# Fourteen sixteenths of a 4 MB weight load moved to the start of the cross stage's last unit, and a VectorE split moved ahead of a division

**Profiler page.** How to read it: one execution, slowest core, us unless ns; L and a number is a source line. 1 busy time by engine, 2 the same in 40 slices (tenths; PEclk the granted TensorE clock), 3 DMA queues, 4 the chain that set the end, 5 groups by cost and what they waited for, 6 DMA issues and landing times.

```text
span 1670.0 us, 37711 instructions
## 1 busy us (share of the span) xinstructions
PE 1604.1 (96%) x15500; PEld 1340.4 (80%) x15500; DVE 1139.2 (68%) x1556; ACT 635.6 (38%) x1593; POOL 229.3 (14%) x300
## 2 busy tenths in 40 slices
PE   5899999999999999969999999999799999999999
PEld 4678888888888887758888889888688888888887
DVE  3677777777777777856787777877686446555633
ACT  2555555555555555545222223222222222122221
POOL 1000000001111111311211112121122102202200
PEclk9999999999999999989999999999899999999999
DMA  6144444444444445463112121122212112211100
GB/s 228 39 113 116 115 113 113 113 115 118 116 116 113 113 114 139 145 236 96 46 51 63 38 69 44 50 63 77 58 51 69 58 26 76 63 57 31 51 26 26
DMA packets 120304, 144.61 MB, mean 87 GB/s; under 512 B 11936, under 2 KB 85792, under 8 KB 118944
## 3 DMA queue, kind: packets, MB, share of 16 engines
q1 hardware_dynamic: 120080, 139.32, 29.2%
q10 hardware_dynamic: 144, 4.19, 0.7%
HBM read 67.97 MB, written 25.17 MB: 56 GB/s over the span
## 4 chain that ended last, share of the span: by engine, by line
PE 87%; DVE 7%; DMA 2%; ACT 1%; issue 1%; SPq 1%; POOL 0%; DVEq 0%; ACTq 0%
PE project L348 49%; PE project L1351 14%; PE scores L1831 3%; PE scores L1829 3%; PE project L1831 3%; PE project L1829 3%; PE scores L775 3%; PE attended_t L794 2%; PE project L1460 2%; PE attended_t L1481 1%; DMA cross_probs_t<-cross_scores_probs 1%; PE scores L544 1%; SPq L634 1%; DVE cross_row_max L1088 1%; DVE self_at_lo L1661 1%
## 5 line engine op out<-in xcount | busy, mean ns | idle before, releaser
L1351 PE MATMUL project<-ff_xt,w_ternary 128*128 128x512 f32 x1024 | 253.1, 389 | 0.0
L1351 PEld LDWEIGHTS project<-ff_xt,w_ternary 128*128 128x128 f32 x1024 | 192.0, 188 | 39.8
L1361 ACT ACTIVATE hidden<-project,b_sb 128x512 f32<-128x512 f32 x128 | 88.2, 689 | 339.3 <-PE project L1351 339.3
L959 ACT ACTIVATE cross_scores_probs<-cross_scores_probs,exp_bias,logit_scale 128x128 f32<-128x128 f32 x256 | 123.0, 482 | 139.1 <-DVE exp_bias L1093 139.1
L348 PE MATMUL project<-self_xt_hi,self_w_hi 128*128 128x256 f32 x512 | 149.2, 291 | 2.4 <-DVE self_w_lo L408 2.4
L348 PE MATMUL project<-self_xt_lo,self_w_hi 128*128 128x256 f32 x512 | 146.2, 285 | 0.0
L348 PE MATMUL project<-self_xt_hi,self_w_lo 128*128 128x256 f32 x512 | 146.0, 285 | 0.0
L959 ACT ACTIVATE cross_probs<-cross_scores,exp_bias,logit_scale 128x128 f32<-128x128 f32 x256 | 122.8, 484 | 4.5 <-DVE exp_bias L1093 4.5
L348 PE MATMUL project<-ctx_hi,cross_w_hi 128*128 128x512 f32 x256 | 105.6, 412 | 15.8 <-DVE ctx_lo L1118 15.8
L348 PE MATMUL project<-cross_w_hi,ctx_hi 128*128 128x512 f32 x256 | 105.5, 412 | 0.0
L348 PEld LDWEIGHTS project<-self_xt_hi,self_w_hi 128*128 128x128 f32 x512 | 99.4, 194 | 4.9 <-issue 2.9
(11 more groups left out here) (172 smaller groups left out, 3994.9 us busy)
## 6 DMA issues: line engine op xcount, KB each, us to landing
ctx_raw<-in_ctx SPq DMA_DIRECT2D x64, 256.0 KB, 3.8
cross_probs_t<-cross_scores_probs SPq DMA_DIRECT2D x128, 128.0 KB, 2.6
cross_probs_t<-cross_scores SPq DMA_DIRECT2D x128, 128.0 KB, 2.7
cross_xt_raw<-in_x_t SPq DMA_DIRECT2D x64, 128.0 KB, 2.5
cross_x<-in_x SPq DMA_DIRECT2D x32, 256.0 KB, 3.2
x<-cross_x SPq DMA_DIRECT2D x32, 256.0 KB, 2.8
self_x<-x SPq DMA_DIRECT2D x32, 256.0 KB, 2.8
self_x_norm<-self_blocks_t SPq DMA_DIRECT2D x64, 128.0 KB, 2.7
```

The source lines that it names most:

```text
L959: last = nc.scalar.activation(c_p[buf][:, cols], c_s[buf][:, cols], ACT.Exp, bias=exp_bias[:, buf, g:g + 1], scale=logit_scale[:, parity(u ...
L1351: last = nc.tensor.matmul(PJ[m % 2][:], w1_q[:, c, cols], x_t[parity(v)][:, c].rearrange("p n a r -> p (n a r)"), start=(c == 0 and x_t is ...
L1361: nc.scalar.activation(h_raw[:, m % 2, :], PJ[m % 2][:], ACT.Relu, bias=b1_sb[:, m:m + 1]).then_inc(h_relu, 1)
```

**Old kernel.**

| | before |
|---|---|
| median of 3 executions | 1671.69 us (1671.13 to 1671.87) |
| profiled execution | 1671.81 us, span 1670.0 us |
| PE busy | 1604.1 us, 96% of the span |
| DVE busy | 1139.2 us, 68% |
| ACT busy | 635.6 us, 38% |
| chain that ended last | PE 87%, DVE 7%, DMA 2% |
| one of a gather's four transfers (128 KB), issue to landing, median | 2.6 us |
| PE busy in 712 to 722 us of the span | 1.14 us |

**Task.**

```python
def reference(x, ctx_1024, mask_1x1xSxS2_bk1, ...):
    x = x + _L0_xattn_ref(_layernorm(x, axis=-1), ctx_1024, ctx_1024, mask_1x1xSxS2_bk1, ...)
    x = x + _L0_attn_ref(_layernorm(x, axis=-1), ...)
    x = x + _L0_ffn_ref(_layernorm(x, axis=-1), L0_ffn_W1, L0_ffn_b1, L0_ffn_W2, L0_ffn_b2)
    return x

def _L0_xattn_ref(Q, K, V, mask, W_Q, W_K, W_V, W_O):
    q, k, v = split(Q @ W_Q.T), split(K @ W_K.T), split(V @ W_V.T)
    e = jnp.einsum('bhqd,bhkd->bhqk', q, k) / jnp.sqrt(jnp.float32(D_K))
    w = jax.nn.softmax(jnp.where(mask, -jnp.inf, e), axis=-1)
    a = jnp.einsum('bhqk,bhkd->bhqd', w, v)
    return heads(a) @ W_O.T

def _L0_ffn_ref(x, W1, b1, W2, b2):
    def _quantize(W):
        gamma = jnp.mean(jnp.abs(W))
        return jnp.clip(jnp.round(W / (gamma + EPS)), -1.0, 1.0)
    h = jax.nn.relu(jnp.einsum('bsd,fd->bsf', x, _quantize(W1)) + b1)
    return jnp.einsum('bsf,df->bsd', h, _quantize(W2)) + b2
```

**Modification.** The load of `w1` is cut in two. Columns of 14 of its 16 parts (512 columns each, 3.67 MB) are loaded from ScalarE's queue behind the copy of K0 of the last unit; the other two parts (0.5 MB) stay at the old place, behind the exponentials of quarter 3. The reader of `w1` waits for both. On VectorE, `a_lo(u, 0)`, which makes the lo part of the attended values of tile 0, stands in the last unit before the division of quarter 2 and no longer behind its block transposes.

```diff
+        W1_EARLY = 14
...
                 exponentials(u, 0)
                 self_w_hi(e, 0)
                 self_qk_out(u, "K0")
+                e.dma_start(w_raw[:, 0, 0:W1_EARLY].rearrange("p k n -> p (k n)"),
+                            w1[:, 0:512 * W1_EARLY]).then_inc(fw_in[0], 16)
                 exponentials(u, 1)
...
                 e.wait_ge(C.stored[0], 16 * K.nt * K.units // 2)
-                e.dma_start(w_raw[:, 0].rearrange("p k n -> p (k n)"), w1).then_inc(fw_in[0], 16)
+                e.dma_start(w_raw[:, 0, W1_EARLY:FC].rearrange("p k n -> p (k n)"),
+                            w1[:, 512 * W1_EARLY:]).then_inc(fw_in[0], 16)
...
                 maxima(u, 3)
+                if K.nt == 2:
+                    a_lo(u, 0)
                 divide(u, 2)
                 probs_blocks(u, 2)
-                if K.nt == 2:
-                    a_lo(u, 0)
                 self_values_out(u, 0)
...
                 if first == 0:
-                    e.wait_ge(fw_in[w], 16)
+                    e.wait_ge(fw_in[w], (32, 16)[w])
```

**Effect.** Change in run time: -0.35%.

| | before | after |
|---|---|---|
| median | 1671.69 us (7 runs, 1670.44 to 1672.93) | 1665.65 us (7 runs, 1664.93 to 1666.75) |
| profiled execution | 1671.81 us, span 1670.0 us | 1665.29 us, span 1663.5 us |

The ratio is 0.9965 with a 95% interval of 0.9953 to 0.9976: faster by 0.35%, that is 5.9 us, between 4.0 and 7.9.

The account below looks back on a forecast made before the run. TensorE bounds the kernel, waiting for the third gather: issued at 710.1 + 6.4 + 0.65 = 717.1, landed at 719.8 against 721.9, leaving about 2 us of the 9. Expected 1669.5 us, range 1663.5 to 1673.0.

Parts of the forecast that it names:

- The low end of the range: Last unit: 1663.5 us, standing for a first gather that slips through beside w1.
- the third gather is set free: End of the cross stage: with 14/16 of w1 moved away, the third gather would land some 9 us earlier.
- the first gather becomes the price: Last unit: the first gather, beside the early part of w1, lands at about 701.2 and not at 693.
- the moment of issue: ScalarE's queue: early part of w1 issued behind the key copy at about 687.9, landed about 12.1 us later.
- VectorE's slip: Third mask addition starts near 701.3, not 694.9; everything to the third gather shifts about 6.4 us, plus 0.65 for the split.
- TensorE's clock: Output projection starts sooner with the early split, then only waits longer for the gather; clock falls again only if the wait returns.
- The way to a slower kernel: First gather lands only near 704, VectorE slips 9 to 10 us: about 1674 us; slower by over 0.2% given 0.13.

**Why the prediction was right, and where its sum was off.**

**The main cause.** Before, 4 MB of w1 were in flight when the last unit's third gather was issued, and TensorE waited 8.9 us for that gather. With 14 of 16 parts loaded earlier, the gather took 3.28 us from its last piece in place of 11.61: 8.33 us won. Two things paid for it: VectorE's third mask addition came 3.15 us later, as it waited 3.09 us for the unit's first gather, next to which the early part now travels, and 0.59 us went to the split placed ahead of the division; 0.67 us of the 3.15 came back on VectorE's way from there. Together the third gather was issued 3.08 us later. 8.33 - 3.08 = 5.25 us, and the trace has TensorE's attended values 5.24 us earlier, counted from the start of the unit. The time fell by 6.0 us (4.0 to 7.9). With the load alone in two parts, and the split where it was, the kernel took 1664.74 us against 1671.11; with the split alone moved it took 1670.76 us against the same 1671.11. So the load is the cause, and the split is no part of the gain.

**How much of it was luck.** The time lies in the stated range of 1663.5 to 1673.0, but that range is wide: 2.2 us of gain were forecast and 6.0 came, and the outcome that came, faster by over 0.2%, had been given 0.32, against 0.55 for a change within 0.2%. The low end of the range was kept for a first gather that slips through beside the load. It did not slip through: it landed 1.3 us behind the load. The time came near that end because the load was issued earlier than forecast.

**Right: the third gather is set free.** I forecast that it would land some 9 us sooner after its issue; it was 8.33, for the gather took 3.28 us and not 2.7. The two late parts did not hold it: they had landed at about 711.4, before its last piece was issued at 711.84. What cost the 0.6 us stays open. The sum also set the gather's landing (719.8) against TensorE's start before (721.9), where the gather had landed at 721.74; that is 0.14 us.

**Right: the first gather becomes the price.** The forecast was that a gather beside the load lands with it, and that VectorE, which must not overwrite the gather's source, waits. With the load issued 10.2 us after the unit's first mask addition, 0.9 us later than the forecast had it, VectorE waited 6.93 us and the kernel took 1668.37 us, against the 6.4 us and 1669.5 us forecast; TensorE's attended values came 2.8 us earlier than before the change, against the 2 us forecast. With only 7 parts early the wait was gone. The Trainium skill, "DMA: Bandwidth & Descriptors", section "Queues, rings and completion order", says that each DMA engine takes turns between the queues it has work for, a packet at a time; the traces agree in so far as a gather of four 128 KB pieces on SyncE's queue, 2.6 to 2.8 us each when alone, is held by a load on ScalarE's queue: its last piece landed 0.8 to 1.3 us behind the load of 14 or 16 parts in every kernel. When the load was issued 2.0 us earlier, its other pieces landed 1.5 to 2.3 us ahead of it, so a piece does not simply wait for the load's end.

**Mis-sized: the moment of issue.** The prediction put the early part's issue behind ScalarE's key copy, at about 687.9, so 9.3 us after the unit's first mask addition. It was issued 6.26 us after it, 3.0 us earlier: ScalarE does not hold a transfer until the activations ahead of it in the program have run. The transfer left at 683.49, 0.1 us after the bias vectors had landed for which the copy waits, and 2.2 us before that copy ran. With the load moved ahead of that copy the issue came at 4.25 us, 1.5 us after the first of the exponentials ahead of it. In the full change the load landed that much sooner, and with it the first gather, and VectorE slipped by 3.15 us at its third mask addition, not by 6.4. That is nearly all of the difference between the 2 us forecast and the 5.2 us in the trace. The trace of the kernel before showed the same behaviour at the old place: w1 was issued at 706.7, 1.1 us after the first of eight exponentials that stand ahead of it and nearly 3 us before the last was done. But the waits ahead of a transfer are not all: with the load placed behind the next eight exponentials, it was issued 3.4 us after the last of these waits was met, again 1.1 us after the first of the eight had started. In both cases five of the eight had not started yet. How far ahead of the activations a transfer can leave is thus limited, and no run measured the limit itself.

**Mis-sized: VectorE's slip.** I let the slip of the third mask addition go through unchanged. It shrank from 3.15 to 2.48 us at the fourth, mainly because a 128x8 operation on the way took 0.60 us where it had taken 1.35. With the load issued later it shrank from 7.00 to 4.69 us. Why VectorE's work goes faster when it starts later no run shows.

**Left out: TensorE's clock.** The forecast was that the early split only lets TensorE's output projection start sooner and then wait longer, at no cost. The projections behind the third gather took 8.13 us, 0.74 more than before, at a mean granted clock of 0.69 between its two levels, 1.2 and 2.4 GHz. TensorE had idled 3.77 us ahead of them and the 32 attended products before them. With the split back at its old place it idled 3.95 us ahead of the output projection, ran that at 0.62, and ran these projections at 1.00 in 5.94 us. With the later issue it idled 2.61 us ahead of them, and they took 5.94 us too. The price does not grow with the idle time: before the change TensorE idled 8.86 us, its granted clock was at 0.50 for nearly the last 6 us of that (716 to 721.8 us), and the projections took 7.39 us. The Trainium skill, "TensorE: Matmul & The Clock Gate", section "What's actually happening", names these same two levels and, from the clock events of three kernels, none between them; a mean between them, as the 0.69 here, is then a stretch with both in it, and the traces agree: behind an earlier wait of 2.38 us the windows of the full change show 0.50 (691 to 693 us) and then 1.00 (695 to 697 us).

**The way to a slower kernel did not come.** The forecast saw about 1674 us if the first gather landed only near 704, so that VectorE slips by 9 to 10 us; it landed at 696.6.

**What to carry to other kernels.**

A large load does not cost its own time alone: here a gather whose pieces land in 2.6 to 2.8 us when alone, issued within some 7 us behind a load of 14 or 16 parts, was complete only 0.8 to 1.3 us after the load had landed. So place a load where the next small transfer has the most slack, and split it by what each place can bear (here 14 parts early cost 3.1 us of waiting and 7 cost none, but the 9 left over held the later gather for 7.2 us). Do not read the moment of issue from the end of the work ahead of a transfer in its engine's program: it can leave well before that, once the waits ahead are met, but not any distance ahead, so look for the row in a trace. Moving work ahead of a wait can move TensorE's idle time to where its slow clock is paid on the chain.

**What the runs showed of the hardware that was not expected.**

- A transfer in ScalarE's program overtakes activations ahead of it: issued at 683.49 us, the copy ahead of it ran from 685.65 to 686.45. It does so only so far: with eight exponentials right ahead of it, it left at 706.68 in the kernel before and at 689.25 with the later issue, both times when the third had just started.
- The landing time of parts of one load, on one queue, each beside the gathers of its own place: 3.6 us for 2 of 16 parts, 7.2 for 7, 10.0 for 9, 11.8 for 14, 13.8 for 16. For 14 parts it was also 12.2 us when issued between a gather's pieces, and 14.6 us when other loads were still on their way, so an earlier issue landed later.
- With the load issued between the pieces of a gather (688.6 to 690.4, the load at 689.25), the quickest piece landed in 2.7 us and the median one in 11.7.
- Seven kernels with an identical program up to the last unit reached it between 676.4 and 679.2 us; two single spans do not settle a difference of that size.
